# First layer's step sizes by ScalarE's Softplus in channel layout, with a new order of sums, scans and banks around them

### Which function is being tuned?

```python
zxbcdt = jnp.einsum('bld,di->bli', hidden_states, W_in)
...
xBC = jax.nn.silu(conv)          # causal convolution of 4 taps
...
dt = jax.nn.softplus(dt + dt_bias)
A = -jnp.exp(A_log)
dA = jnp.exp(dt * A)
...
    h = h * dA_t[:, :, None, None] + (dt_t[:, :, None] * x_t)[..., None] * B_t[:, None, None, :]
    y = jnp.einsum('bhpn,bn->bhp', h, C_t)
...
y = y + D_skip * x
y = y * silu(gate)
y = y * rsqrt(mean(y * y) + EPS) * norm_w
return jnp.einsum('bld,do->blo', y, W_out)
```

### What does the change do?

The softplus becomes one ScalarE activation on the 16 rows as they lie in the projection's bank (`softplus`), followed at once by the decay's exponential with -exp(A_log) as a scale by partition. The steps alone are turned to tokens (`turn_steps`) and copied out by VectorE (`steps_in`); `turn_a` and the arithmetic of `soft` are gone. Decays are sent and loaded ahead of C. The second chunk's output projection moves from bank 4 (`ps_f`) to bank 6, both sums of squares go to one place of bank 5, the normalization inside the stages moves from VectorE to ScalarE (with two more small GpSimd operations for its bias), the scans are split in halves, and the orders of all engines change as shown.

```diff
@@ -158,22 +157,27 @@
+    bcr = sb("a_bcr", [64, HALO + T], F32)
+    turning = sb("a_turning", [P, T], F32)
+    sending = sb("a_sending", [P, T], F32)
     exc = sb("a_exc", [P, T], F32)
     bw = sb("a_bw", [P, C, H, N], F32)
     gs = sb("a_gs", [P, C, P], F32)
     btok = sb("a_btok", [P, C, N], F32)
-    z, e, u, l, one, dt, a = (sb("a_" + n, [P, C, H], F32) for n in ("z", "e", "u", "l", "one", "dt", "a"))
-    e16 = sb("a_e16", [H, T], F32)
+    dt = sb("a_dt", [P, C, H], F32)
+    by_head = slice(Z0, Z0 + H)
+    bcs, steps = turning[0:64], turning[by_head]
+    cs, e16 = sending[0:N], sending[by_head]
+    nega, dtb = terms[by_head, 0:1], terms[by_head, 1:2]
 
     ps_t = psum[:, 0:2].rearrange("p q (c t) -> p q c t", c=4)
     ps_r = psum[:, 2:4].rearrange("p q (m t) -> p q m t", m=2)
     ps_f = psum[:, 4]
     ps_y = psum[:, 5:7].rearrange("p r (c t) -> p r c t", c=2 * G)
...
@@ -259,22 +262,20 @@
         def decays(s):
             sp.wait_ge(s_e16, s + 1)
             sp.dma_start(da_d[s].rearrange("j h t -> h j t"), e16.rearrange("h (j t) -> h j t", j=C)).then_inc(s_daw, 16)
+            sp.wait_ge(s_daw, 16 * s + 16)
+            for j in range(C):
+                wait(sp, s_yp, R * (C * (s - 1) + j + 1))
+                sp.dma_start(L[j].rearrange("p h t -> p (h t)"), da_d[s, j].rearrange("h t -> (h t)").partition_broadcast(P)).then_inc(s_L[j], 16)
+            for g in range(G):
+                for i in range(HG):
+                    sp.dma_start(ex[i * N:(i + 1) * N, g, :].rearrange("p (j t) -> p j t", j=C),
+                                 da_d[s, :, g * HG + i, :].partition_broadcast(N)).then_inc(s_exd, 16)
             sp.wait_ge(s_cs, s + 1)
             sp.dma_start(c_d[s], cs).then_inc(s_cw, 16)
-            sp.wait_ge(s_daw, 16 * s + 16)
-            for j in range(C):
-                wait(sp, s_yp, R * (C * (s - 1) + j + 1))
-                sp.dma_start(L[j].rearrange("p h t -> p (h t)"), da_d[s, j].rearrange("h t -> (h t)").partition_broadcast(P)).then_inc(s_L[j], 16)
-                if j == 0:
-                    wait(sp, s_yp, R * C * s)
-                    for g in range(G):
-                        for i in range(HG):
-                            sp.dma_start(ex[i * N:(i + 1) * N, g, :].rearrange("p (j t) -> p j t", j=C),
-                                         da_d[s, :, g * HG + i, :].partition_broadcast(N)).then_inc(s_exd, 16)
-                    sp.wait_ge(s_cw, 16 * s + 16)
-                    wait(sp, s_ex, s)
-                    for i in range(HG):
-                        sp.dma_start(exc[i * N:(i + 1) * N, :], c_d[s]).then_inc(s_exc, 16)
...
-            inverse_root(pool, order, mv[:, j, 1:2], powers, mv[:, j, 2:3]).then_inc(s_std, 1)
+            order(inverse_root(pool, order, mv[:, j, 1:2], powers, mv[:, j, 2:3]))
+            order(pool.tensor_tensor(mv[:, j, 3:4], mv[:, j, 0:1], powers[:, 3:4], ALU.mult))
+            pool.tensor_tensor(mv[:, j, 3:4], mv[:, j, 3:4], mv[:, j, 2:3], ALU.mult).then_inc(s_std, 1)
 
...
         for s in range(NS):
             if s:
                 tree(C * s - 2)
+                scale(C * s - 2)
                 tree(C * s - 1)
-                scale(C * s - 2)
-                scale(C * s - 1)
                 norm(C * s - 2)
             else:
-                pool.wait_ge(s_small, 80)
+                pool.wait_ge(s_small, 64)
             if s + 1 < NS:
                 halos(s)
             if s:
+                scale(C * s - 1)
                 norm(C * s - 1)
         following_stage["constants"]()
         following_stage["bound"](0)
@@ -405,23 +407,19 @@
         def bc(s):
             act.wait_ge(s_bp, s + 1)
             wait(act, s_bhalo, s)
-            act.activation(bcr[:, HALO:HALO + T], ps_m[:, 0:T], ACT.Copy).then_inc(s_bcr, 1)
+            act.activation(bcr[:, HALO:HALO + T], ps_m[0:64, 0:T], ACT.Copy).then_inc(s_bcr, 1)
             wait(act, s_cw, 16 * s)
             wait(act, s_gp, s)
             act.activation(bcs, ps_m[0:64, 0:T], ACT.Identity, bias=cvec[0:64, M, 4:5], scale=cvec[0:64, M, 3:4]).then_inc(s_bacc, 1)
 
-        def exp(s):
-            act.wait_ge(s_dt, 2 * s + 1)
-            act.activation(e, e, ACT.Exp).then_inc(s_exp, 1)
-
-        def log(s):
-            act.wait_ge(s_dt, 2 * s + 2)
-            act.activation(l, u, ACT.Ln).then_inc(s_ln, 1)
+        def softplus(s):
+            wait(act, s_zt, s)
+            act.activation(steps, ps_m[by_head, 0:T], ACT.Softplus, bias=dtb).then_inc(s_dt, 1)
 
         def decay(s):
-            act.wait_ge(s_at, s + 1)
+            act.wait_ge(s_dt, s + 1)
             wait(act, s_daw, 16 * s)
-            act.activation(e16, ps_f[0:H, 0:T], ACT.Exp).then_inc(s_e16, 1)
+            act.activation(e16, steps, ACT.Exp, scale=nega).then_inc(s_e16, 1)
 
         def bc_out(s):
             act.wait_ge(s_bconv, s + 1)
@@ -492,16 +490,22 @@
                                      ps_m.rearrange("p (g h d) -> p g h d", g=G, h=HQ)[:, :, i, :], ACT.Copy, scale=mask[:, i:i + 1])
             ins.then_inc(s_stm, 1)
 
+        def normalize(n):
+            j = n % C
+            act.wait_ge(s_std, n + 1)
+            act.activation(xr[:, j, :], xr[:, j, :], ACT.Identity, bias=mv[:, j, 3:4], scale=mv[:, j, 2:3]).then_inc(s_done, 1)
+
         high_piece(0)
         turn(0)
         for i in range(1, NX):
             high_piece(i)
-        act.wait_ge(s_small, 80)
+        act.wait_ge(s_small, 64)
         bc(0)
+        softplus(0)
         act.wait_ge(s_prep, 1)
         act.activation(nega, nega, ACT.Exp).then_inc(s_prep, 1)
-        exp(0)
-        log(0)
+        act.wait_ge(s_prep, 3)
+        decay(0)
         act.wait_ge(s_const, 15 + HQ)
         evict(0, 0)
         high_piece(NX)
@@ -515,14 +519,15 @@
             evict(s, 2)
             if s:
                 high_y(C * s - 1)
-                square(C * s - 1)
-            decay(s)
             bc_out(s)
             evict(s, 3)
-            gram(s)
+            if s:
+                square(C * s - 1)
             for q in range(4):
                 silu(s, q)
-                if q:
+                if q == 0:
+                    gram(s)
+                else:
                     tokens(s, q - 1)
             for p in range(4):
                 gate(s, p)
@@ -540,11 +545,14 @@
                 for i in range(NG, NW):
                     high_piece(i)
             own_heads(C * s)
+            if s:
+                normalize(C * s - 2)
+                normalize(C * s - 1)
             if s + 1 < NS:
                 bc(s + 1)
-                exp(s + 1)
+                softplus(s + 1)
+                decay(s + 1)
                 evict(s + 1, 0)
-                log(s + 1)
             else:
                 high_piece(NW + 1)
             own_heads(C * s + 1)
@@ -593,37 +601,20 @@
                 dve.wait_ge(s_xh, C * s + j + 1)
                 dve.tensor_tensor(xtl[:, ks(j), :], xf[:, ks(j), :], xth[:, ks(j), :].bitcast(F32), ALU.subtract).then_inc(s_xl, 1)
 
-        def soft(s, part):
-            if part == 0:
-                dve.wait_ge(s_zt, s + 1)
-                order(dve.tensor_tensor(z, ps_f[:, 256:256 + C * H].rearrange("p (j h) -> p j h", j=C),
-                                        dtb.unsqueeze(1).broadcast_to([P, C, H]), ALU.add))
-                dve.scalar_tensor_tensor(out=e, in0=z, scalar=-1.0, in1=z, op0=ALU.mult, op1=ALU.min).then_inc(s_dt, 1)
-                dve.wait_ge(s_bacc, s + 1)
-                dve.wait_ge(s_bcr, s + 1)
-                taps(bcs, bcr[0:64], cvec[0:64, M, :], s_bconv)
-            elif part == 1:
-                dve.wait_ge(s_exp, s + 1)
-                dve.tensor_scalar(u, e, 1.0, None, ALU.add).then_inc(s_dt, 1)
-                dve.wait_ge(s_dt, 2 * s + 2)
-                order(dve.tensor_scalar(one, u, 1.0, None, ALU.is_equal))
-            else:
-                dve.wait_ge(s_ln, s + 1)
-                order(dve.scalar_tensor_tensor(out=u, in0=u, scalar=-1.0, in1=one, op0=ALU.add, op1=ALU.add))
-                order(dve.reciprocal(u, u))
-                order(dve.tensor_tensor(l, l, u, ALU.mult))
-                order(dve.tensor_tensor(l, l, one, ALU.add))
-                order(dve.tensor_tensor(l, l, e, ALU.mult))
-                wait(dve, s_xdt, 4 * s)
-                dve.scalar_tensor_tensor(out=dt, in0=z, scalar=0.0, in1=l, op0=ALU.max, op1=ALU.add).then_inc(s_rdt, 1)
-                dve.wait_ge(s_rdt, s + 1)
-                wait(dve, s_at, s)
-                dve.tensor_tensor(a, dt, nega.unsqueeze(1).broadcast_to([P, C, H]), ALU.mult).then_inc(s_a, 1)
+        def conv_bc(s):
+            dve.wait_ge(s_bacc, s + 1)
+            dve.wait_ge(s_bcr, s + 1)
+            taps(bcs, bcr, cvec[0:64, M, :], s_bconv)
+
+        def steps_in(s):
+            dve.wait_ge(s_zt, s + 1)
+            wait(dve, s_xdt, 4 * s)
```

(144 more changed lines are left out.)

### Where does the old version spend its time?

How to read it: one execution, slowest core, us unless ns; L and a number is a source line. 1 busy time by engine, 2 the same in 40 slices (tenths; PEclk the granted TensorE clock), 3 DMA queues, 4 the chain that set the end, 5 groups by cost and what they waited for, 6 DMA issues and landing times.

```text
span 1123.2 us, 17876 instructions
## 1 busy us (share of the span) xinstructions
PE 1061.2 (94%) x6800; PEld 927.2 (83%) x6800; DVE 733.3 (65%) x1311; ACT 573.0 (51%) x1190; POOL 321.8 (29%) x433
## 2 busy tenths in 40 slices
PE   5789999999999997899999999899999999999997
PEld 5778888888888885788999998888888888888886
DVE  6799989898989988856866687855342233223213
ACT  6857766667668673565665556662302311321320
POOL 1013223140413213334443534313312312321331
PEclk9889999999999998999999999999999999999999
DMA  6504031313213065401011100408012002002001
GB/s 198 194 10 144 32 120 47 102 52 97 91 57 128 2 213 188 174 25 38 1 38 39 39 11 28 142 24 295 1 42 72 0 28 85 1 1 76 1 1 57
DMA packets 41589, 81.20 MB, mean 72 GB/s; under 512 B 7456, under 2 KB 13472, under 8 KB 39456
## 3 DMA queue, kind: packets, MB, share of 16 engines
q1 hardware_dynamic: 41504, 80.06, 20.9%
HBM read 67.19 MB, written 12.85 MB: 71 GB/s over the span
## 4 chain that ended last, share of the span: by engine, by line
PE 61%; DVE 18%; ACT 10%; issue 5%; POOL 3%; DMA 2%; SPq 1%; POOLq 0%; DVEq 0%; ACTq 0%
PE banks L1875 21%; PE banks L821 13%; PE banks L1888 11%; PE banks L1523 8%; PE banks L1491 4%; DVE a_L L682 2%; PE banks L940 2%; DVE c_gx L1382 1%; PE banks L890 1%; PE banks L932 1%; DVE a_ygl L726 1%; ACT L428 1%; ACT L424 1%; DVE c_cv L1358 1%; ACT a_xs L456 1%
## 5 line engine op out<-in xcount | busy, mean ns | idle before, releaser
L1775 ACT ACTIVATE d_sg<-banks,d_gs 128x512 f32<-128x512 f32 x64 | 44.0, 688 | 224.9 <-PE banks L1875 224.9
L1818 DVE SCALAR_TENSOR_TENSOR d_h<-banks,d_us,d_sg 128x512 f32<-128x512 f32 x64 | 48.0, 751 | 163.7 <-PE banks L1875 151.4
L1749 POOL TENSOR_TENSOR d_hl<-d_h,d_hh 128x512 fp32r<-128x512 f32 x64 | 83.3, 1302 | 158.2 <-ACT d_hh L1779 158.1
L1888 PE MATMUL banks<-d_wd,d_hh 128*128 128x512 f32 x256 | 101.1, 395 | 0.0
L1888 PE MATMUL banks<-d_wd,d_hl 128*128 128x512 f32 x256 | 100.9, 394 | 0.0
L340 POOL TENSOR_TENSOR a_sg<-a_sg 128x512 f32<-128x512 f32 x16 | 31.1, 1943 | 223.7 <-ACT a_sg L448 223.7
L658 DVE SCALAR_TENSOR_TENSOR a_xs<-a_xpre,a_cvec,a_xs 128x256 f32<-128x256 f32 x192 | 90.1, 538 | 2.8 <-ACT a_xs L456 2.8
L472 ACT ACTIVATE a_xdt<-banks,a_dt 128x64 f32<-128x64 f32 x256 | 56.6, 349 | 41.2 <-PE banks L890 41.2
L821 PE MATMUL banks<-a_xth,a_wxh 128*128 128x256 f32 x256 | 76.6, 299 | 0.6 <-DVE a_wxl L577 0.6
L821 PE MATMUL banks<-a_xth,a_wgh 128*128 128x256 f32 x256 | 74.9, 293 | 0.0
L821 PE MATMUL banks<-a_xtl,a_wxh 128*128 128x256 f32 x256 | 74.1, 289 | 0.0
(11 more groups left out here) (283 smaller groups left out, 3117.1 us busy)
## 6 DMA issues: line engine op xcount, KB each, us to landing
a_L<-decays SPq DMA_DIRECT2D x16, 1024.0 KB, 5.0
a_xf<-in_x_turned SPq DMA_DIRECT2D x16, 256.0 KB, 3.0
a_xr<-in_x SPq DMA_DIRECT2D x16, 256.0 KB, 2.7
tokens<-a_xr SPq DMA_DIRECT2D x16, 256.0 KB, 4.8
c_xb<-tokens SPq DMA_DIRECT2D x16, 256.0 KB, 3.2
d_xin<-tokens SPq DMA_DIRECT2D x16, 256.0 KB, 4.9
d_r<-tokens SPq DMA_DIRECT2D x16, 256.0 KB, 2.7
d_wd_codes<-in_down_w SPq DMA_DIRECT2D x4, 1024.0 KB, 9.3
```

The costliest lines, as they stand in the source:

```text
L1749: pool.tensor_tensor(hl[:, m, :], h32[:, m % 2, :], hh[:, m, :].bitcast(F32), ALU.subtract).then_inc(s_hl, 1)
L1775: act.activation(sg[:, m % 2, :], ps_g[:, m % 2, :], ACT.Silu, scale=gs[:, m:m + 1]).then_inc(s_sg, 1)
L1818: dve.scalar_tensor_tensor(out=h32[:, m % 2, :], in0=ps_u[:, m % 2, :], scalar=us[:, m:m + 1], in1=sg[:, m % 2, :], op0=ALU.mult, op1=ALU. ...
L1888: ins = pe.matmul(ps_o[:, c % 2, :], h[:, m, cols(c)], wd[:, m, :], start=(m == 0 and h is hh), stop=(m == M - 1 and h is hl))
```

### What were the times without the change?

| what | before |
|---|---|
| median of 3 runs | 1123.78 us (1123.45 to 1126.69) |
| profiled execution, its own time | 1124.91 us |
| its span | 1123.2 us |
| TensorE matmul (PE) busy | 1061.2 us, 94% |
| VectorE (DVE) busy | 733.3 us, 65% |
| ScalarE (ACT) busy | 573.0 us, 51% |
| GpSimd (POOL) busy | 321.8 us, 29% |
| mean granted TensorE clock | 0.975 |
| the chain that ended last | PE 61%, DVE 18%, ACT 10%, issue 5%, POOL 3%, DMA 2% |

### What was expected?

TensorE was taken as the floor of the first layer's stages; waits, turn of decays, clock and first stage summed to about 26 us, less 5 us for losses, giving 1103 us, range 1089 to 1114 us.

### Did it help?

The edit saved 2.3% of the run time.

The changed kernel takes 1098.22 us (median of 4 runs, 1097.13 to 1100.45) where the kernel before takes 1123.76 us on the same chip (1123.45 to 1126.69, 4 runs): a ratio of 0.9769, 95% interval 0.9753 to 0.9785, or 25.5 us less. The profiled executions span 1123.2 us before and 1095.4 us after, so the profiles account for 27.8 us.

The account below looks back on a forecast made before the run.

Parts of the forecast that it names:

- TensorE as the floor of a stage: First layer's stages: TensorE, 47.5 us of work in a 49 us window, bounds; VectorE's relief pays only as TensorE waits for it.
- Waits of 5.4 us for the step rows, 4.2 us for bank 4 and most of 6.4 us for C: First layer's stages: TensorE gets back its waits before the first turn, second output projection and Gram product, about 14 us.
- The wait for C: Gram product: most of its 6.4 us wait goes because the decay, with its 1.28 us table load, leaves ScalarE's queue ahead.
- The clock, about 1 us a stage and 6 us in all: Stage's start: the clock's fall, mean 0.97 against 1.00, mostly goes with the waits, about 1 us a stage, 6 in all.
- The turn of the decays, 2 us: First layer's stages: the turn of the decays goes and takes perhaps 2 us more with it.
- The 4.1 us wait of the first stage behind the output weights: First stage: decays leave early, output weights land earlier, and the 4.1 us wait for the state behind them mostly ends.
- Five us taken off: Loss of 5 us: ScalarE's Softplus, Exp and two loads before eviction, second state product's wait, second layer's start with GpSimd's operations.
- The way to end slower: Each stage: ScalarE's longer queue holds back the next eviction and state product by 1.5 us, about 1130 us; chance slower 0.04.

### Why was the prediction right, and where it missed?

The main cause of the 25.5 us is that TensorE no longer waits for PSUM bank 4 at the stage's start and, because it does not, its clock no longer falls there. The second output projection used to share that bank with the Gram product, so it waited until ScalarE had read the Gram product out. Moving only this bank (and, to make room in it, the sums of squares), on a kernel that already had the new steps, took it from 1114.4 to 1100.0 us; the whole change takes 1098.2 us, and the ranges of the two overlap (1099.0 to 1100.8 and 1097.1 to 1100.5). Putting only the bank back into the changed kernel, with the read of the Gram product early again, took it to 1118.2 us, with a wait of 1.4 us a stage in place of the 0.6 of the kernel before. The Softplus and the decays by channels, which the change is named for, gave 9.3 us by themselves. So of the 25.5 us the steps gave 9.3, the bank on top of them 14.3, and the split scans, the moved normalization and the other orders no more than the 2 us that are left.

The Trainium skill (PSUM — Partial Sum Buffer, section on bank collisions) says that two engines may not use one bank in the same partitions at once and that the hardware does not hold one of them back. The wait is therefore the program's own, a semaphore that the change takes out; no run here shows a collision.

Point by point:

- The forecast was 1103 us, 1089 to 1114; measured were 1098.2. The forecast gain was 20.8 us, the measured one 25.5. That the time lies well inside the range is in part luck: the start, the clock and TensorE's own work gave more than their terms, and a wait that the sum did not have took back part of what the other waits gave.
- TensorE as the floor of a stage: right. Two kernels whose VectorE work was the same 45.1 us a stage had stages of 50.7 and 48.0 us, one with the bank's wait and one without; and 44.1 and 45.1 us of VectorE work gave the same 48.0 to 48.1 us.
- Waits of 5.4 us for the step rows, 4.2 us for bank 4 and most of 6.4 us for C would go, about 14 us: they went (all, all, and 4.8 us), so this term was right. The prediction did not see two others: the carried state's product no longer waits for VectorE to read its bank (2.7 us in the six steady stages), and the second state product now waits for VectorE's weights instead, 7.9 us over seven stages where it was 0.2.
- The wait for C would go because the decay and its 1.28 us table load leave ScalarE's queue: this step was wrong as the one reason. With the decay and its load put back at the stage's start of the changed kernel it took 1097.8 us, no more than without. In the steady stages either move was enough: the new steps alone ended the wait, with the sums' square still ahead of C on ScalarE, and so did all the rest of the change with the old softplus kept. In the first stage the new steps were needed: the wait there was 3.5 us with the old softplus and 1.6 us with the new steps alone.
- The clock, about 1 us a stage and 6 us in all: right in kind, and a little small. It measured 1.5 us in each of five steady stages, 7.6 us. The prediction put it down to all the waits together; the runs put it down to the bank. With the new steps alone, the other two waits gone and the bank's left at 0.9 us, the clock still fell in four of six stages; with the old softplus and all the rest of the change, the bank's wait gone and that for the step rows left at 0.5 us, it fell in none.
- The turn of the decays, 2 us: too small for what TensorE's work lost. At full clock it fell from 47.89 to 47.13 us a stage, 4.6 us in six stages, and with the new steps alone to 47.40. How much of this is the turn itself and how much closer packing was not separated.
- The 4.1 us wait of the first stage behind the output weights would mostly end: this step was wrong, 3.7 us are left. The loads were issued at 37.1 us instead of 44.9, but behind them stood the splitting of the weights on ScalarE and VectorE. The start gave 7.8 us in another way: the first copy of x for the next stage came 3.4 us earlier and the interval behind it was 4.4 us shorter. The new steps alone gave 3.6 of the 7.8 us; steps and bank together gave 5.5. What gave the last 2.3 us stays open: in two profiles of the changed kernel with one small edit each (two additions on VectorE; the decay put back) this stretch took 1.2 and 1.5 us longer.
- Five us taken off for longer ScalarE queues and the second layer's start: what was lost was the new wait for the weights instead; behind the first layer's last turn the kernel is 1.6 us shorter, not longer.
- The way to end slower, ScalarE holding back the eviction and the state product by 1.5 us a stage, did not come about: in the six steady stages TensorE waits for ScalarE nowhere, and the second state product at most 1.0 us, for VectorE.

The two halves add up by chance: 9.3 us for the steps alone and 16.1 us for all but the steps make 25.4. In the steady stages of the profiles they overlap (6.1 and 15.3 us where the change gives 18.4), and in the start they give less together than the change (3.6 and 1.7 us where it gives 7.8).

Left open: why the clock held in two of six stages that had the same 0.9 us wait as the four where it fell. With the kernel before's 0.6 us, which came right behind the wait for C, it fell in five of six, with the 1.4 us of the bank put back in all six.

### What carries over to other kernels?

A wait of half a microsecond in front of a full TensorE can cost more than itself (here 0.6 us of waiting for the bank, and 1.5 us more where the clock fell): read the granted clock by stage beside the list of waits, and price a wait with the stretch at half clock behind it. When a result bank is shared by two products, the second one can inherit the first reader's queue; a free bank can be worth more than the work taken out (here 14.3 against 9.3 us). Before crediting a change with the part it is named for, run that part alone and the other parts alone.

### What did the runs show of the hardware that was not expected?

The clock fell to its lower level after quite short breaks: with the bank put back into the changed kernel TensorE waited 1.4 us among a few small matmuls, and for more than three us behind that the granted clock was 0.50 (1.2 GHz) although the engine had work throughout.

VectorE ran slower beside GpSimd. The subtraction of 128x1024 that takes 1.21 us alone took 2.01 to 2.03 us where GpSimd was summing squares, once in each of seven stages of the changed kernel:

```profile
357.50 1.29 POOL L341 TENSOR_TENSOR a_sg<-a_sg 128x512 f32<-128x512 f32 x1 [19.21 <-ACT a_sg L446]
357.86 2.01 DVE L718 TENSOR_TENSOR a_ygl<-a_xs,a_ygh 128x1024 fp32r<-128x1024 f32 x1
358.87 1.60 POOL L342 TENSOR_TENSOR a_sg<-a_sg 128x256 f32<-128x256 f32 x1
...
364.06 1.21 DVE L718 TENSOR_TENSOR a_ygl<-a_xs,a_ygh 128x1024 fp32r<-128x1024 f32 x1
```

This is how two more additions on VectorE, 1.96 us a stage, raised its busy time by only 0.28 us: they took over the stretch beside GpSimd from other operations. It is also the larger part of why the change, which takes operations of some 4.6 us a stage off VectorE by the means of the kernel before, shortened its busy time by only 3.0 us (47.1 to 44.1): in the kernel before this subtraction and the product with the gate took 1.22 us each in the mean of the six steady stages, after it 1.61 and 1.44, and there are two of each in a stage.

ScalarE's table loads were 1283 ns each, for Softplus as for Exp. The Trainium skill (ScalarE activation tables: per-element evaluation and per-set limits, section on what a function is on this engine) says that two functions of different sets are one load of 1283 ns apart; this trace agrees, as Softplus and the Exp behind it each had a load of their own, eight and seven in the changed kernel.
